# Attention layers: the weighed values are turned and divided on VectorE by 32x32 squares, with the work of a step spread anew

## The diff under test

The eight transposes of the sums and the four of the divided values leave TensorE, and the copy of both blocks' sums leaves ScalarE (it stays for the last unit). In their place VectorE transposes each block of `ps_o` by 32x32 squares (512 elements on each partition), which brings each head's sum beside its values, takes the reciprocals, multiplies into PSUM bank `ps_d[1]` (256 elements), and transposes that by squares into SBUF (256 elements). The first block's transpose stands in slot 12 of the step in which the unit is `c`, the second's in slot 1 of the next step, in which it is `d`; the divisions stand in slots 0 and 2, each behind the row maximum of its slot. The features come out in another order, so the rows of the output weights and the bias are permuted on the host. The output projection stands in slot 6 in every stage (it was 7 in stage 0) and the residual in slot 7 (it was 8 and 7). The feed-forward matmuls, in four groups before (slots 9, 11, 14 and within them), stand in slots 9, 10, 10, 11 and 12, 13, 14, 14. The last unit keeps its own path with TensorE's transposes.

```diff
@@ -49,12 +49,12 @@
 
 
 AT = {
-    "pe_turn_sums": (3, 3), "dve_normalise": (3, 3), "pe_turn_ctx": (6, 5, 5), "act_take_ctx": (6, 5, 5),
-    "pe_project_out": ((7, 7), (6, 6), (6, 6)), "dve_residual": (8, 7), "dve_norm": 7, "pool_rstd": 9,
-    "dve_centre": 11, "dve_norm_out": (14, 15), "pe_hidden": (9, 9, 11, 11), "act_relu": (9, 9, 11, 11),
-    "pe_ffn_out": (14, 14, 14, 14), "dve_ffn_residual": (15, 15),
+    "dve_turn_weighed": (12, 1), "dve_divide": (0, 2), "act_take_ctx": (1, 5),
+    "pe_project_out": (6, 6), "dve_residual": 7, "dve_norm": 7, "pool_rstd": 9,
+    "dve_centre": 11, "dve_norm_out": (14, 15), "pe_hidden": (9, 10, 10, 11), "act_relu": (9, 10, 10, 11),
+    "pe_ffn_out": (12, 13, 14, 14), "dve_ffn_residual": (14, 15),
     "act_max_hi": (8, 0), "dve_max_lo": (9, 1), "pe_turn_max": (10, 3), "act_take_max": (10, 3),
-    "pe_weigh": (8, 0), "act_take_sums": (11, 1),
+    "pe_weigh": (8, 0), 
     "pool_bias": 1, "pool_hand_over": 14, "pool_bias_t": 14, "pe_count": 3, "dve_some": 3,
     "pe_q": (4, 4), "dve_take_q": 4, "act_part_q": 5, "pool_lo_q": 6, "pe_k": (5, 5), "act_take_k": 6, "act_part_k": (7, 6, 6), "pool_lo_k": 8,
     "pe_fill_v": (4, 5), "act_load_ffn": 14, "act_last_sums": 9, "pe_last_residual": 9, "pe_last_sums": 12, "dve_last_normalise": 12, "pe_last_ctx": 13, "pe_last_weigh": 12,
...
@@ -92,6 +92,11 @@
         self.batch = self.u - BATCH * self.stage
 
 
+def in_sbuf(unit):
+
+    return unit.stage == 1 or unit.u_min == 2 * BATCH
+
+
 def reached(eng, sem, unit, per, count, back=0):
 
     least = per * (unit.u_min - back) + count
...
@@ -616,26 +621,10 @@
                                       start=(k == 0), stop=(k == HALVES - 1), tile_position=(0, 32 * i))
                 last.then_inc(pv_mm if groups[-1] == 1 else last_pv, 1)
 
-            def turn_sums(d, q):
-
-                if q == 0:
-                    reached(pe, sums_out, d, 2, 2)
-                    reached(pe, d_done, d, 1, 1, back=1)
-                for g in range(GROUPS):
-                    last = nc.tensor.transpose(ps_d[q][:, g * P:(g + 1) * P], sums[:, g, q * P:(q + 1) * P], ident[:])
-                last.then_inc(sums_turned, 1)
-
-            def turn_ctx(d):
-                reached(pe, normed, d, 2, 2)
-                for f in range(HALVES):
-                    for q in range(HALVES):
-                        last = nc.tensor.transpose(ps_d[0][:, f * TOKENS + q * P:f * TOKENS + (q + 1) * P],
-                                                   ctx_tok[:, q, f * P:(f + 1) * P], ident[:])
-                last.then_inc(ctx_turned, 1)
-
             def project_out(d, m):
                 if m == 0:
                     reached(pe, ctx_out, d, HALVES, HALVES)
+                    reached(pe, d_done, d, 1, 1, back=1)
                 w_out = wo[d.stage]
                 if d.stage < 2:
                     for k in range(HALVES):
...
@@ -790,7 +774,7 @@
                     if c.valid and is_last(c) and k == AT["pe_last_ctx"]:
                         turn_last_ctx(c, 0)
                     for m in range(HALVES):
-                        if d.valid and k == AT["pe_project_out"][d.stage][m]:
+                        if d.valid and k == AT["pe_project_out"][m]:
                             project_out(d, m)
                     if d.valid and d.stage == 1:
                         for m2 in range(4):
...
@@ -864,17 +848,36 @@
                 nc.vector.tensor_tensor(mx_parts[:, :, :, 1], mx[c.p][:, :, j], mx_parts[:, :, :, 0].bitcast(F32),
                                         ALU.subtract).then_inc(max_lo, 1)
 
-            def normalise(d, q):
-                reached(dve, sums_turned, d, HALVES, q + 1)
-                reached(dve, normed, d, 2, 2, back=1)
-                nc.vector.reciprocal(rcp[:, q], ps_d[q][:].rearrange("p (s c) -> p s c", c=32)[:, :, HEAD]
-                                     ).then_inc(rcp_set, 1)
-                reached(dve, ctx_turned, d, 1, 1, back=1)
-                reached(dve, rcp_set, d, 2, q + 1)
-                of = ps_d[q][:].rearrange("p (s c) -> p s c", c=32)[:, :, 0:HEAD]
-                to = ctx_tok[:, q].rearrange("p (s r) -> p s r", r=HEAD)
-                nc.vector.tensor_tensor(to, of, rcp[:, q, :, None].broadcast_to([P, HEADS, HEAD]),
-                                        ALU.mult).then_inc(normed, 1)
+            def weighed_at(unit, j):
+
+                return sums[:, 0:2].rearrange("p s q -> p (s q)") if j == 0 and in_sbuf(unit) else ps_d[0][:]
+
+            def turn_weighed(c, j):
+
+
+                reached(dve, pv_mm, c, BLOCKS, j + 1)
+                if j == 0:
+                    reached(dve, normed, c, BLOCKS, BLOCKS, back=1)
+                else:
+                    reached(dve, normed, c, BLOCKS, 1)
+                    reached(dve, d_done, c, 1, 1, back=1)
+                nc.vector.transpose(weighed_at(c, j), ps_o[:]).then_inc(sums_out, 1)
+
+            def divide(d, j):
+
+
+                reached(dve, sums_out, d, BLOCKS, j + 1)
+                of = weighed_at(d, j).rearrange("p (g c f) -> p g c f", g=2, f=32)
+                by = rcp[:, j].rearrange("p (g c) -> p g c", g=2)
+                nc.vector.reciprocal(by, of[:, :, :, HEAD]).then_inc(rcp_set, 1)
+                reached(dve, d_done, d, 1, 1, back=1)
+                reached(dve, rcp_set, d, BLOCKS, j + 1)
+                divided = ps_d[1][:, j * TOKENS:(j + 1) * TOKENS]
+                nc.vector.tensor_tensor(divided.rearrange("p (c g f) -> p g c f", g=2, f=HEAD), of[:, :, :, 0:HEAD],
+                                        by[:, :, :, None].broadcast_to([P, 2, TOKENS // 32, HEAD]), ALU.mult).then_inc(normed, 1)
+                reached(dve, normed, d, BLOCKS, j + 1)
+                reached(dve, ctx_out, d, HALVES, j + 1, back=1)
+                nc.vector.transpose(sums[:, 2 + j], divided).then_inc(ctx_turned, 1)
 
             def residual(d):
                 reached(dve, o_mm, d, 1, 1)
...
@@ -1021,17 +1023,20 @@
                     filling = a.valid and a.u_min <= 1
                     if a.valid and k == (0 if filling else AT["dve_some"]):
                         set_some(a)
-                    for q in range(HALVES):
-                        if d.valid and k == AT["dve_normalise"][q]:
-                            normalise(d, q)
+                    for j, of in ((0, c), (1, d)):
+                        if of.valid and not is_last(of) and k == AT["dve_turn_weighed"][j]:
+                            turn_weighed(of, j)
                     if a.valid and k == (0 if filling else AT["dve_take_q"]):
                         take_q(a)
                         if a.u_min == 0:
                             rest_of_first(e, a)
-                    if d.valid and d.stage < 2 and k == AT["dve_residual"][d.stage]:
+                    if d.valid and d.stage < 2 and k == AT["dve_residual"]:
                         residual(d)
                     if b.valid:
                         row_max(b, k)
+                    for j in range(BLOCKS):
+                        if d.valid and k == AT["dve_divide"][j]:
+                            divide(d, j)
                     if d.valid and d.stage == 2 and k == AT["dve_norm"]:
                         norm(d)
                     if c.valid and is_last(c) and k == AT["dve_last_normalise"]:
...
@@ -1138,19 +1143,17 @@
                 nc.scalar.activation(probs[:, probs_at(block_of(slot), slot % BLOCK_SLOTS)], ps_t[slot % 2][:], ACT.Exp,
                                      scale=SCALE).then_inc(exp_done, 1)
 
-            def take_sums(c, half):
-                reached(act, pv_mm, c, BLOCKS, half + 1)
-                if half == 0:
-                    reached(act, sums_turned, c, HALVES, HALVES, back=1)
-                nc.scalar.copy(sums[:, 2 * half:2 * half + 2],
-                               ps_o[:].rearrange("p (g q) -> p g q", g=2)).then_inc(sums_out, 1)
-
-            def take_ctx(d):
-                reached(act, ctx_turned, d, 1, 1)
-                reached(act, o_mm, d, 1, 1, back=1)
-                for f in range(HALVES):
-                    nc.scalar.activation(ctx_feat[:, f], ps_d[0][:, f * TOKENS:(f + 1) * TOKENS], ACT.Identity,
-                                         bias=col(d.stage, "v")[:, f:f + 1]).then_inc(ctx_out, 1)
+            def take_sums(c):
+                reached(act, pv_mm, c, BLOCKS, 1)
+                nc.scalar.copy(sums[:, 0:2], ps_o[:].rearrange("p (g q) -> p g q", g=2)).then_inc(sums_out, 1)
+
+            def take_ctx(d, f):
+                if f == 0:
+                    reached(act, o_mm, d, 1, 1, back=1)
+                    reached(act, d_done, d, 1, 1, back=1)
+                reached(act, ctx_turned, d, HALVES, f + 1)
+                nc.scalar.activation(ctx_feat[:, f], sums[:, 2 + f], ACT.Identity,
+                                     bias=col(d.stage, "v")[:, f:f + 1]).then_inc(ctx_out, 1)
 
             def relu(d, m2):
```

(35 more changed lines are left out.)

## What the kernel has to compute

```python
def _mha(xq, xkv, Wq, bq, Wk, bk, Wv, bv, Wo, bo, mask, h):
    b, lq, d = xq.shape
    dk = d // h
    q = (xq @ Wq + bq).reshape(b, lq, h, dk).transpose(0, 2, 1, 3)
    k = (xkv @ Wk + bk).reshape(b, -1, h, dk).transpose(0, 2, 1, 3)
    v = (xkv @ Wv + bv).reshape(b, -1, h, dk).transpose(0, 2, 1, 3)
    scores = jnp.einsum('bhqd,bhkd->bhqk', q, k) / jnp.sqrt(jnp.float32(dk))
    scores = jnp.where(mask, scores, jnp.float32(-1000000000.0))
    prob = jax.nn.softmax(scores, axis=-1)
    out = jnp.einsum('bhqk,bhkd->bhqd', prob, v)
    out = out.transpose(0, 2, 1, 3).reshape(b, lq, d)
    return out @ Wo + bo
x = tgt + _mha(tgt, tgt, ...)                       # stage 0
x = x + _mha(x, encoder_out, ...)                   # stage 1
x = x + (jax.nn.relu(x @ W1 + b1) @ W2 + b2)        # stage 1, HIDDEN = 1024
# stage 2: the second layer's attention (no biases) + query, then
return (out - mu) * jax.lax.rsqrt(var + LN_EPS) * gamma + beta
```

## Baseline

| what | before |
|---|---|
| time, median of 3 runs | 676.74 us (675.53 to 678.26) |
| profiled execution: its time / its span | 679.46 us / 677.6 us |
| TensorE matmuls (PE) busy | 652.2 us, 96% |
| VectorE (DVE) busy | 388.3 us, 57% |
| ScalarE (ACT) busy | 447.7 us, 66% |
| GpSimd (POOL) busy | 247.4 us, 37% |
| chain of waits that ended last | PE 79%, issue 6%, DVE 6%, ACT 4%, DMA 3% |
| TensorE's mean granted clock | 0.982 of full speed |

### One profiled run, no edit

The page is one execution under the profiler, slowest core; times in us unless marked ns, Lnnn a source line. Parts: engine busy times, 40 slices in busy tenths (PEclk is TensorE's granted clock), DMA queues, the critical chain, the costliest instruction groups (busy, mean ns, idle before and its releaser), DMA issues.

```text
span 677.6 us, 16763 instructions
## 1 busy us (share of the span) xinstructions
PE 652.2 (96%) x5376; PEld 554.1 (82%) x5376; DVE 388.3 (57%) x1052; ACT 447.7 (66%) x956; POOL 247.4 (37%) x265
## 2 busy tenths in 40 slices
PE   8799999999999999999999999999999999999884
PEld 7688788888888788888888888888888888878663
DVE  4567666767677653525253526261625877787734
ACT  4367877778787864747465746465656777777642
POOL 4427426444364534141413332222222554553100
PEclk9779999999999999999999999999999999999988
DMA  4746655457686762424242626262534576654110
GB/s 135 197 142 201 189 147 164 134 153 201 174 233 184 199 164 86 127 87 125 80 132 71 167 73 164 73 157 82 143 94 129 143 206 163 196 144 141 58 49 32
DMA packets 94518, 93.82 MB, mean 138 GB/s; under 512 B 17441, under 2 KB 84385, under 8 KB 94449
## 3 DMA queue, kind: packets, MB, share of 16 engines
q1 hardware_dynamic: 90848, 87.21, 45.1%
q10 hardware_dynamic: 2736, 3.34, 1.7%
q0 software_dynamic: 864, 2.40, 1.2%
HBM read 28.69 MB, written 6.29 MB: 52 GB/s over the span
## 4 chain that ended last, share of the span: by engine, by line
PE 79%; issue 6%; DVE 6%; ACT 4%; DMA 3%; SPq 1%; ACTq 1%; POOL 0%; DVEq 0%; POOLq 0%
PE ps_s L548 13%; PE ps_o L613 12%; PE ps_t L594 11%; PE ps_d L668 8%; PE ps_d L679 8%; PE ps_a L494 6%; PE ps_o L494 4%; PE ps_d L642 4%; PE ps_t L589 3%; PE ps_d L649 2%; PE ps_d L632 2%; DVE ps_s L858 1%; DVE mx L852 1%; DVE rcp L870 1%; ACT stack L1102 1%
## 5 line engine op out<-in xcount | busy, mean ns | idle before, releaser
L1138 ACT ACTIVATE probs<-ps_t 128x512 f32<-128x512 f32 x384 | 226.0, 596 | 143.8 <-PE ps_t L594 140.3
L852 DVE TENSOR_REDUCE mx<-ps_s 128x2 f32<-128x512 f32 x288 | 193.2, 688 | 159.0 <-PE ps_s L548 156.8
L548 PE MATMUL ps_s<-stack 96*128 96x256 f32 x576 | 129.6, 308 | 6.4 <-DVE mx L858 2.8
L594 PE MATMUL ps_t<-stack 100*128 100x256 f32 x576 | 117.2, 286 | 0.0
L548 PEld LDWEIGHTS ps_s<-stack 96*128 96x128 f32 x576 | 91.7, 195 | 13.9 <-DVE mx L858 6.9
L858 DVE CUSTOM_DVE_ANT_0 ps_s<-ps_s,bias 128x256 f32<-128x256 f32 x192 | 78.0, 447 | 40.8 <-PE ps_s L548 39.8
L613 PE MATMUL ps_o<-probs,v_c 128*32 128x256 f32 x1520 | 92.0, 382 | 0.5 <-ACT kf L1061 0.5
L594 PEld LDWEIGHTS ps_t<-stack 100*128 100x128 f32 x576 | 89.6, 191 | 2.2 <-ACT probs L1138 1.2
L1308 POOL TENSOR_TENSOR q_parts<-qf,q_parts 128x512 fp32r<-128x512 f32 x23 | 29.2, 1272 | 144.1 <-ACT q_parts L1087 144.1
L613 PEld LDWEIGHTS ps_o<-probs,v_c 128*32 128x32 f32 x1520 | 44.6, 109 | 31.2 <-issue 0.7
L1341 POOL COPY bias_c<-bias_a 128x512 bf16<-128x512 bf16 x24 | 14.6, 609 | 144.9 <-issue 91.1
(11 more groups left out here) (140 smaller groups left out, 1043.9 us busy)
## 6 DMA issues: line engine op xcount, KB each, us to landing
stack<-q_parts SPq DMA_DIRECT2D x144, 128.0 KB, 2.8
stack<-k_parts SPq DMA_DIRECT2D x144, 128.0 KB, 2.5
stack<-stack SPq DMA_DIRECT2D x96, 192.0 KB, 3.3
x_wait<-res SPq DMA_DIRECT2D x16, 256.0 KB, 2.2
xq<-x_wait SPq DMA_DIRECT2D x16, 256.0 KB, 3.2
xkv<-in_ctx SPq DMA_DIRECT2D x16, 256.0 KB, 4.1
res<-x_wait SPq DMA_DIRECT2D x16, 256.0 KB, 2.8
raw<-in_mask SPq DMA_DIRECT2D x16, 256.0 KB, 4.5
```

The lines of the kernel that those rows point to most:

```text
L548: last = mm(ps_s[slot % 2][:, q * TOKENS:(q + 1) * TOKENS], q_stack[j][b.p][0:STACK_ROWS, slab, q * P:(q + 1) * P], k_stack[0:STACK_ROWS], ...
L594: last = mm(ps_t[slot % 2][:, k * TOKENS:(k + 1) * TOKENS], k_stack[0:MAX_ROWS, k * P:(k + 1) * P], q_stack[j][c.p][0:MAX_ROWS, slab, :], ...
L852: nc.vector.tensor_reduce(mx[b.p][:, :, place[0], place[1], place[2]], ps_s[slot % 2][:].rearrange("p (t q) -> p t q", t=HALVES), AXIS.X, ...
L1138: nc.scalar.activation(probs[:, probs_at(block_of(slot), slot % BLOCK_SLOTS)], ps_t[slot % 2][:], ACT.Exp, scale=SCALE).then_inc(exp_done, 1)
```

## Timing with the edit

The kernel now needs 1.2% more time.

The changed kernel took 686.95 us (684.25 to 687.5, 4 runs) beside 677.5 us (675.53 to 681.14, 4 runs) for the kernel before: a ratio of 1.0124, with a 95% interval of 1.0102 to 1.0147. By the medians it is slower by about 9.4 us. (The ratio is formed over all runs; the quotient of the two medians is 1.0139.)

What follows compares the result with a forecast made beforehand. TensorE was taken to set the pace, with VectorE right behind. Of at most 30 us, 0.6 us gained by slot 6 and some 0.2 us given back left 0.4 us a unit, 23 times, 9 us: 667.5 us, range 651 to 681.

Steps and rivals of the forecast that it cites:

- What leaves TensorE: TensorE's chain: eight and four transposes a unit go, 1.31 us a unit, at most 30 us over 23 units.
- The price of a square transpose: On VectorE: about 0.65 us for 512 elements, estimated from the row maximum, and about 0.4 us for the later transpose.
- VectorE's whole addition: VectorE per unit: 3.5 us of new work against 1.35 us of division lost, so 2.15 us more.
- The named way to the slow side: Square transposes cost double, scores wait in slots 3, 6, 13 to 15: 690 us; slower by over 0.5% had chance 0.18.
- The scores of slot 3 would begin 0.3 us sooner: Slot 3: scores cannot begin before row maximum 1 ends at 171.45, so 0.3 us gained instead of 0.87.
- Slot 6 would begin 0.6 us sooner: Slot 6, begun at 176.45: row maximum 4 ends near 175.85, so it gains 0.6 us in all.
- VectorE's turning of the first block in slot 12: Slot 12: VectorE's turning gives back some 0.2 us in the crowded stages 0 and 2.
- The feed-forward spread over six groups: The feed-forward slots: spreading this work was counted as nothing.
- ScalarE's relief frees the exponentials: On ScalarE: losing two copies frees the exponentials a little; no size given.

Runs made afterwards that it cites:

- the first division short: The changed kernel with the first block's division in slot 0 done on 32 of its 256 tokens only, leaving out values: 681.3 us, ratio 1.0042 to the kernel before.

## Review

### Why the prediction was wrong

The forecast was 667.5 us in a range of 651 to 681; the kernel took 686.95 us, 1.24% more than before (1.02% to 1.47%). The main cause: the new path loses time in stage 2, where VectorE has the layer norm besides. With stage 2 alone put back on TensorE's transposes the kernel took 675.53 us, a ratio of 0.9958 to the kernel before instead of 1.0124. By the profiles, stage 2 lost 10.75 us while stages 0 and 1 gained 3.35 us; the forecast had some 6 us gained in stages 0 and 1 and 3 us in stage 2. How stage 2 loses it is shown in part. Of the 5.4 us that its four full steps lost, 3.6 us came back when one VectorE operation no longer met a GpSimd operation; but with ScalarE's bias one slot earlier that meeting was gone from three of the four steps and they still took 94.65 us (91.11 before the change), so the meeting is not all. Of the 5.3 us lost at the end, 4.4 us stand in TensorE's work at the lower clock. The rest is open.

- **What leaves TensorE: right.** Twelve transposes and 1.31 us a step were named as the most that can be gained (30 us off 676.74 leave 646.7 us, where the forecast wrote 646). The transposes are gone; TensorE's busy time fell by only 12.7 us; this also holds the matmuls that ran longer at the end.
- **The price of a square transpose: nearly right.** 0.65 and 0.4 us were estimated; 0.72 and 0.45 us were measured. VectorE's whole addition was right too: 2.15 us a unit, or 49.5 us, and it is busy 50.5 us more. The named way to the slow side, double these prices and 690 us, did not happen; that the time came out near it is chance.
- **The scores of slot 3 would begin 0.3 us sooner: wrong, 0.02 us gained.** The forecast gave the low part of the maximum, a VectorE operation on 24 elements, 0.25 us. In the step read it took 0.97 us (166.86 to 167.83) and ended 0.04 us behind GpSimd's subtraction (166.50 to 167.79), and it stands ahead of the turning and the row maximum on which TensorE waits. In the two steps of stage 0 in which it took 0.41 and 0.45 us, the step was 0.5 us shorter; no run tested this by itself. That VectorE is the bound at this place was right.
- **Slot 6 would begin 0.6 us sooner: wrong, 0.1 us, and behind it the projection waited.** Counted from the second block's weighed values, the scores of slot 6 began after 8.90 us before and after 8.77 us now. The output projection began after 10.55 us and now after 9.94 us, 0.6 us sooner; but it was also moved ahead of slot 7's work, which is 0.7 us, so nothing of this comes from the transposes. It waited for ScalarE, whose second bias stood behind the exponential of slot 5. The forecast followed VectorE and TensorE and never asked where ScalarE stands in its own order. With that bias one slot earlier, and nothing else, a step became 0.63 us shorter and the kernel took 676.77 us (ratio 0.9964). This is the second cause.
- **VectorE's turning of the first block in slot 12 gives back some 0.2 us a step in stages 0 and 2: the step that failed most.** In stage 0 it did no harm that the chain shows. In stage 2 a gain of 0.4 us a step was left in the sum, and the full steps lost 1.35 us each in the mean (5.41 us in four). The turning stands behind the norm's centring and delays the row maxima, and the norm's last operation then starts 0.05 us behind GpSimd's subtraction: 1.51 us instead of 0.48. With that operation one slot earlier and no work taken away, the four steps lost only 1.8 us and the kernel took 684.07 us beside 678.08. The forecast had no term for VectorE and GpSimd meeting, though such a meeting (1.29 to 1.30 us for 24 elements) stood in three of the four full steps before the change.
- **The end was not in the sum.** 5.34 us were lost in the last 70 us. One output projection ran at a granted clock of 0.50 behind an idle wait and took 5.4 instead of 2.9 us. The weighed values behind it took 3.53 instead of 1.91 us at a mean clock below 0.8. With stage 2 put back the same wait for the residual stands on the chain, the projection keeps its pace of 1.10 us for its first part, and the last stretch takes 68.94 us.
- **The feed-forward spread over six groups counted as nothing: right.** Alone, it gave a ratio of 0.9991 (0.9966 to 1.0015).
- **ScalarE's relief frees the exponentials: not seen.** ScalarE is busy 20.3 us less, but its idle time in front of the exponentials grew from 143.8 to 184.4 us; they wait for TensorE as before.

With stage 2 as before and ScalarE's second bias one slot earlier, together, the kernel took 668.9 us, a ratio of 0.9855 (0.9837 to 0.9873). Why TensorE's clock fell more at the end in the changed kernel was not tested by itself.

### What to carry to other kernels

Work taken off the busiest engine is worth only what the next wait lets through: follow the new value through every engine's own order, also through the one that only adds a bias, before taking a gain into the sum. Do the sum for each stage, since an engine with room in two of them may have none in the third, and count the drain at the end apart. Where two engines can hold each other up, look at what the other one runs at that time. A single number in a table of slots was here worth 10 us (686.95 to 676.77), as much as the whole change lost.

### What the runs showed of the hardware

- VectorE's transpose by 32x32 squares of four-byte values from PSUM took 0.72 us for 512 elements on each of 128 partitions (0.71 us when it wrote to SBUF), about the price of a row maximum over as many (0.69 us), and 0.45 us for 256.
- A VectorE operation with two inputs in SBUF that started 0.05 us behind GpSimd's subtraction of two tensors took 1.51 us instead of 0.48 us. One of only 24 elements took up to 1.32 us instead of 0.14 to 0.20 us: wherever it started within such a subtraction, it ended 0.03 to 0.05 us behind its end. Which of the two starts first decides it: in the kernel with the first division short, VectorE's operation began at 529.49 and took 0.48 us, and the subtraction, begun at 529.64, took 1.47 instead of 1.28 us.
- Beside GpSimd's operation with one SBUF input (1.93 us) the 24-element operation took 0.45 us when it began 0.20 us into it. Operations that began 0.54 us or later into it were not held (0.48 us for the 256 elements).
- TensorE's granted clock was 0.50 in the stretch 635 to 640 us, behind the stretch in which its matmuls were busy 3.20 of 5 us. The Trainium skill, "TensorE: Matmul & The Clock Gate", Part 1, tells of two levels, 1.2 and 2.4 GHz. The 0.50 is the lower one, and a value between, as the 0.90 of the stretch before, is read here as a mean over both.
